# Products into an unread PSUM bank at TensorE's long waits in the last three rounds of a graph network

### What does this kernel compute?

```python
h = relu(layernorm(x)); x = x + L0(h, adj)   # hypergraph convolutions: products with (adj != 0), W1, W2
h = relu(layernorm(x)); x = x + L1(h, adj)   # graph attention: softmax over masked logits, times h @ W, elu
h = relu(layernorm(x)); x = x + L2(h, adj)   # alpha = adj * exp(leaky(sj + si)), T = alpha / rowsum
                                             # relu(h @ Wk0 + T h @ Wk1 + T T h @ Wk2 + biases)
h = relu(layernorm(x)); x = x + L3(h, adj)   # w = softmax_nodes(sum_m(q k' * adj)); w * v
```

### Which lines change?

Two helpers are added to TensorE's program. Each waits for semaphores that say when bank 5 is free, and then issues n products of a 128x128 part of the weight W1 with 512 columns of the same weight, into bank 5, where nobody reads them. In round 32 there are 16 at the start, 6 between the two late transposes, 2 before and 4 after the product with the adjacency; in round 33, 6 before and 5 after the tail's transpose; in round 34, 6 before the tail's transpose. All else stays.

```diff
+            def spare(r, n):
+
+                if r.i == GROUPS:
+                    pe.wait_ge(S["whs_ready"], r.mid(G))
+                else:
+                    pe.wait_ge(S["p2_copied"], r.late(G))
+                for _ in range(n):
+                    pe.matmul(ps[:, 5, :], w1s[0][:, 0, 0:P], w1s[0][:, 0, :], start=True, stop=True)
+
+            def spare_mid(r, n):
+
+                pe.wait_ge(S["p2_copied"], r.mid(2))
+                for _ in range(n):
+                    pe.matmul(ps[:, 5, :], w1s[0][:, 0, 0:P], w1s[0][:, 0, :], start=True, stop=True)
+
...
+                if not r.steady and r.i == GROUPS:
+                    spare(r, 16)
                 if r.has_mid:
                     mid_h2(r, 0)
                     mid_h2(r, 1)
+                if not r.steady and r.i > GROUPS:
+                    spare(r, 6)
                 if r.has_tail:
                     tail_turn(r)
+                if not r.steady and r.i == GROUPS + 1:
+                    spare(r, 5)
...
                     late_h3(r, 0)
                 if r.has_front:
                     front_sums(r, 2)
+                if not r.steady and r.i == GROUPS:
+                    spare_mid(r, 6)
                 if r.has_late:
                     late_h3(r, 1)
...
                     next_y(r, 1)
+                if not r.steady and r.i == GROUPS:
+                    spare_mid(r, 2)
                 if r.has_late:
                     late_ak(r)
...
                     front_att(r, 3)
+                if not r.steady and r.i == GROUPS:
+                    spare_mid(r, 4)
                 if r.has_late:
                     late_turn(r)
```

### Where does the old version spend its time?

How to read it: one execution, slowest core, us unless ns; L and a number is a source line. 1 busy time by engine, 2 the same in 40 slices (tenths; PEclk the granted TensorE clock), 3 DMA queues, 4 the chain that set the end, 5 groups by cost and what they waited for, 6 DMA issues and landing times.

```text
span 1543.6 us, 35514 instructions
## 1 busy us (share of the span) xinstructions
PE 1457.8 (94%) x9936; PEld 1323.4 (86%) x9936; DVE 1236.9 (80%) x4492; ACT 929.4 (60%) x2121; POOL 1073.9 (70%) x1074
## 2 busy tenths in 40 slices
PE   4799999999999999999999999999999999999975
PEld 4688888899888899888889988889988888998864
DVE  6577888888888888888888888888888888888773
ACT  3255575656666656657565666665665756566644
POOL 4567767678767667766767876766776676787623
PEclk9799999999999999999999999999999999999987
DMA  4000111101111110111110111111011111011001
GB/s 153 21 15 22 35 49 49 48 20 41 47 35 48 48 37 24 48 34 48 48 48 20 41 46 35 48 48 39 22 48 34 48 48 48 20 41 47 15 28 48
DMA packets 75362, 63.20 MB, mean 41 GB/s; under 512 B 2880, under 2 KB 70848, under 8 KB 75200
## 3 DMA queue, kind: packets, MB, share of 16 engines
q1 hardware_dynamic: 75328, 62.80, 12.4%
HBM read 37.62 MB, written 16.78 MB: 35 GB/s over the span
## 4 chain that ended last, share of the span: by engine, by line
PE 72%; DVE 12%; issue 6%; ACT 4%; POOL 3%; SPq 1%; DMA 0%; DVEq 0%; POOLq 0%; ACTq 0%
PE ps L313 31%; PE ps L298 18%; PE ps L317 16%; PE ps L399 4%; POOL hT_lo L881 3%; DVE wh L1306 2%; DVE q L1278 2%; PE ps L339 2%; DVE pT L1284 2%; ACT hT L691 1%; DVE yT_lo L1028 1%; ACT hT_hi L691 1%; DVE qmax L1290 1%; DVE qak L1312 1%; DVE rz L1301 0%
## 5 line engine op out<-in xcount | busy, mean ns | idle before, releaser
L669 ACT ACTIVATE p<-ps,rs 128x256 f32<-128x256 f32 x384 | 157.5, 476 | 361.5 <-PE ps L317 246.5
L881 POOL TENSOR_TENSOR hT_lo<-hT,hT_hi 128x512 fp32r<-128x512 f32 x128 | 164.8, 1291 | 91.0 <-ACT hT_hi L691 71.5
L929 POOL TENSOR_TENSOR x3n<-p,x 128x512 f32<-128x512 f32 x64 | 80.5, 1280 | 177.3 <-ACT p L749 177.3
L876 POOL TENSOR_TENSOR rs<-var_e,neg_half 128x4 f32<-128x4 f32 x160 | 165.2, 1033 | 23.8
L313 PE MATMUL ps<-wl_hi,h2T_hi 128*128 128x256 f32 (+1 forms) x768 | 163.4, 294 | 0.1
L313 PE MATMUL ps<-wl_lo,h2T_hi 128*128 128x256 f32 (+1 forms) x768 | 154.7, 282 | 0.0
L317 PE MATMUL ps<-wl_hi,h2T_lo 128*128 128x256 f32 (+1 forms) x768 | 154.5, 283 | 0.0
L298 PE MATMUL ps<-p,alT 128*128 128x256 f32 (+1 forms) x512 | 138.2, 381 | 0.7 <-DVE z L1250 0.6
L399 PE MATMUL ps<-ident,h 128*128 128x128 f32 x768 | 122.3, 282 | 9.2 <-DVE h L1129 6.2
L313 PEld LDWEIGHTS ps<-wl_hi,h2T_hi 128*128 128x128 f32 x768 | 121.7, 190 | 2.2 <-DVE p L1230 0.5
L399 PEld LDWEIGHTS ps<-ident,h 128*128 128x128 f32 x768 | 94.0, 149 | 30.5 <-DVE h L1129 9.4
(11 more groups left out here) (170 smaller groups left out, 4540.4 us busy)
## 6 DMA issues: line engine op xcount, KB each, us to landing
x_in<-in_x SPq DMA_DIRECT2D x32, 512.0 KB, 4.6
out_x<-x SPq DMA_DIRECT2D x32, 512.0 KB, 2.9
adj_f<-in_adjT SPq DMA_DIRECT2D x32, 256.0 KB, 3.7
adj_m<-in_adjT SPq DMA_DIRECT2D x32, 256.0 KB, 2.8
adj_l<-adj_m SPq DMA_DIRECT2D x32, 256.0 KB, 2.3
hsq<-in_rows SPq DMA_DIRECT2D x1, 1152.5 KB, 9.2
vqk<-in_l_wk SPq DMA_DIRECT2D x3, 256.0 KB, 8.2
x<-in_w1T SPq DMA_DIRECT2D x1, 512.0 KB, 6.2
```

The source lines that it names most:

```text
L669: return act.activation(dst, src, ACT.Copy, scale=scale)
L876: pool.tensor_tensor(rs[:, layer, :], var_e[:, layer, :], neg_half[:], ALU.pow).then_inc(done, G)
L881: pool.tensor_tensor(hTs[1][:, hc, :], hT[:, hc, :], hTs[0][:, hc, :], ALU.subtract).then_inc(S["hT_lo"], 1)
L929: pool.tensor_tensor(x3n[:, s], p0[:, s], x2[:, s], ALU.add).then_inc(S["x3_ready"], 2)
```

### What were the times without the change?

| what | value |
|---|---|
| median of 3 runs | 1546.77 us (1546.16 to 1547.7) |
| time of the profiled execution | 1545.5 us |
| its span, first to last instruction | 1543.6 us |
| mean granted TensorE clock | 0.984 |
| busy: TensorE, VectorE, ScalarE, GpSimd | 94%, 80%, 60%, 70% |
| TensorE busy, 1355 to 1375 us (full rounds) | 19.50 of 20 us |
| TensorE busy, 1485 to 1495 us | 5.89 of 10 us |
| TensorE busy, 1515 to 1525 us | 4.30 of 10 us |

### What did the forecast say?

The drain was taken as bound by a chain through TensorE, VectorE and ScalarE, with TensorE partly at the lower clock. Gains of 0.9, 0.3 and 1.0 us, at most about 2.2, were cut to 1.8: 1545.0 us, range 1543.4 to 1546.9.

### What happened to the run time?

About level: a run takes 0.15% less time than it did.

| | before | with the change |
|---|---|---|
| median of 22 runs each | 1545.16 us (1543.16 to 1547.7) | 1543.01 us (1541.97 to 1544.23) |
| span of the profiled execution | 1543.6 us | 1540.6 us |
| mean granted TensorE clock | 0.984 | 0.989 |

The ratio is 0.9985, 95% interval 0.9979 to 0.9992: 1.2 to 3.2 us less, 2.15 us between the medians.

A forecast was written before the change was run, and what follows sets the result against it.

The forecast's parts named there:

- a later fall of the clock: After each group transposes trickle in and the clock may still fall later; so 1.8 us taken, not at most 2.2 us.
- The first wait: Round 32's start: sixteen products, about 3.7 us, fit the 4.07 us wait; 0.9 us plus about 0.3 us come back.
- The score products of round 33: Round 33: one score product, 2.03 us, would take an estimated 1.0 us; 1.0 us back if ScalarE's copies follow.
- The small groups: Groups of 6, 5, 4 and 2 products: 1.4, 1.2, 0.9, 0.5 us in waits about that size, costing nearly nothing.
- The way to the other side: First sixteen stay at lower level, 7.4 us; transposes over 3 us late, about 1549.9 us; slower by over 0.2%: 0.07.

### Why the prediction missed the time and had the main mechanism

**The cause of the outcome.** The kernel became 2.15 us faster (1545.16 to 1543.01 us, ratio 0.9985, interval 0.9979 to 0.9992), for the main part (about 1.7 us by the traces) because the extra products keep TensorE's clock at 2.4 GHz through pauses of the last three rounds, the drain, after which it had run at 1.2 GHz. Most of that comes from the eleven products of round 33: with these alone the kernel took 1543.3 us beside 1545.73 us, ratio 0.9985, and its span was 1541.1 us in the median against 1543.3 us. From the adjacency product of round 32 to that of round 33 the four traces with the eleven all show 13.62 us; the four without show 14.67, 14.76, 15.14 and 16.09 us, in the mean 1.5 us more. With every added product in place but 4 columns wide instead of 512, the ratio was 0.9997 (0.9988 to 1.0006), the stretch 15.14 us and the clock 0.54 from 1520 to 1524 us. So within the span it is the work of the products that counts, not that instructions stand there. About 0.5 us has another cause, which stays open: the time outside the span had a median of 1.79 us with the change and of 2.29 and 2.26 us in 33 and 21 runs of the kernel before, and the kernel with 4-column products had 1.84 us too.

**Where the prediction failed: the level it started from.** The forecast was 1545.0 us: 1546.77 us, the median of three runs, less 1.8 us, with 1543.4 us as the lower bound. The 22 runs of the kernel before beside the changed one have a median of 1545.16 us and go from 1543.16 to 1547.7 us. That is 1.6 us lower than the start of the sum, nearly as much as the whole change; 1.8 us less than it is 1543.4 us. (Two later sets of 33 and 21 runs had medians of 1545.73 and 1545.76 us, so the level itself is known to some 0.6 us only.) The time, 1543.01 us, was 0.4 us below the range. The forecast difference, 1.8 us less, was within the measured 1.2 to 3.2 us, but partly by luck: the gain behind the first wait was taken too large by about 0.6 us and that of the score products in round 33 too small by 0.5 us, the 0.4 us held back for a later fall of the clock stand against a loss of 0.4 us in round 34 that was not seen, and the 0.5 us outside the span were in no term. The scatter is in the runs themselves: in eight traces whose instructions are the same up to there, the adjacency product of round 31 starts between 1479.46 and 1482.44 us. Most of it arises in the first 80 us: eight transposes there start at 79.22 us in the trace with the early adjacency product and at 82.80 us in that with the late one. Another adjacency product, halfway, started at 796.67 and 800.10 us in these two, and from there to round 31 all traces take 682.3 to 682.8 us. The runs of the kernel before scatter outside the span as well, by 1.8 to 3.1 us a run; those of the change have 1.74 to 1.84 us there.

**The first wait (forecast: 1.2 us back).** Too much. It was said that sixteen products fit into the 4.07 us wait and cost nothing: they took 3.91 us and ended 0.82 us before the transposes. It was also said that the clock then stays up and VectorE's 0.89 us of idle time goes. In the trace of the change it did, and the stretch from the first transpose of round 32 to the attention columns (sij, on VectorE) fell from 8.30 to 7.08 us. But in three further traces with the sixteen the clock fell one step later, as the transposes ended or just behind them, and the stretch was 7.80, 7.90 and 8.06 us. The four traces with the sixteen have a mean of 7.71 us, the four without 8.35 us (7.93 to 8.98): about 0.6 us, or 0.4 us if the trace with the 4-column products, the one with 8.98 us, is left out. The sixteen alone gave a ratio of 0.9992 (0.9983 to 1.0001), which the times don't tell from nothing.

**The score products of round 33 (forecast: 1.0 us back).** Too little, since it was read from one trace, where only the first product was slow (2.03 us) and the stretch between the adjacency products was 14.76 us. With the sixteen alone the clock was down for two of them and part of the third (2.06 and 1.92 us for two). The four traces give about 1.5 us in the mean. That all traces with the eleven stop at 13.62 us is because another chain is longer then. The chain of waits (start us, us, what) ran through TensorE before the change:

```profile
1525.88 1.28 PE ps L313 x4
...
1527.72 0.70 PE ps L313 x4
```

and runs through GpSimd and ScalarE after it:

```profile
1522.39 1.03 POOL rs L903
...
1523.54 1.19 POOL x L931
...
1524.82 1.30 POOL x L931
...
1526.19 0.19 ACT x L759
...
1527.16 0.27 ACT vqk L696
```

**The small groups (forecast: cost nearly nothing).** Wrong for round 34. Its six products did not hold the clock: it was at 1.00 when they began at 1530.58 us, 0.75 from 1531.0 to 1531.5 us and 0.50 after that. They took 2.34 us in a pause of 1.75 us, and the stretch from the last adjacency product to the end took 12.36 us against 11.98 to 12.06 us without them. With these six as the only addition it was 12.68 us, and the ratio 1.0006 (0.9997 to 1.0015). Without them, the rest of the change took 1542.36 us beside 1545.73 us, ratio 0.9979. The twelve small products in the middle of round 32 filled their pauses as forecast, but were not needed: with sixteen and eleven alone the ratio was 0.9982 (0.9973 to 0.9991).

**The sum.** By the means of the traces, 0.6 + 1.5 - 0.4 = 1.7 us within the span (1.5 us if the 4-column trace is left out of the first term), and 0.5 us outside it: an estimate of 2.2 us, inside the measured 1.2 to 3.2 us. The median spans, against 1543.3 us before, give 2.1 us for the change and 2.2 us for the eleven alone; why the eleven alone come out at more than their 1.5 us is open, as single runs scatter by several us. The two profiled spans differ by 3.0 us, more than the change gives: 0.7 us of it lie ahead of the first added product, where the attention products took 3.40 us at a clock of 0.52 before and 2.35 us at 1.00 after. Seven of eight traces show no such fall there, the one with only the six of round 34 among them. How often the kernel before has it, and what the sixteen bring over many runs, stays open.

**The way to the other side.** That the sixteen might run at the lower level for 7.4 us was not seen: in all four traces that have them they took 3.89 to 3.91 us.

### What carries over to other kernels?

When TensorE pauses at a hand-over chain and the work behind the pause is on the critical path, idle products in an unread bank can be worth the clock that they keep; put them where the next TensorE work is dense and ends the chain, and not ahead of a tiny last operation, where they can only be late. Size a term that hangs on the clock from several traces, never from one. For a change of some 0.1%, compare stretches between fixed instructions of the two traces, not spans, look at the time outside the span as well, and take the level from many runs.

### What did the hardware show that I had not expected?

- The clock's level is not a function of the instruction stream. The same eight attention products took 3.40 us in one trace and 2.35 us in the seven others. The sixteen were followed by a fall in three traces and not in the fourth, and one of the three has the same instructions up to round 34 as the fourth. The Trainium skill, "TensorE: Matmul & The Clock Gate", section "What's actually happening", says that the activity window of the clock gate is free-running and does not reset when a kernel starts. By that rule falls land at other places in each run, and the traces agree.
- The clock can fall although TensorE is far from idle: with the sixteen alone TensorE was busy 1.25 of the 2 us from 1490 to 1492 us, with transposes that came in a trickle, and the clock, 1.00 until then, was 0.60 in the next microsecond and 0.50 from 1493 to 1495 us.
- A pause does not by itself cost clock: before the change TensorE was busy 0.34 of 2 us from 1502 to 1504 us, and the granted clock stayed at 1.00.
